# Wo's sums issued behind head 5, silu repeated by transpositions, and four LayerNorm tiles on ScalarE

**Profiler page.** The page is one execution under the profiler, slowest core; times in us unless marked ns, Lnnn a source line. Parts: engine busy times, 40 slices in busy tenths (PEclk is TensorE's granted clock), DMA queues, the critical chain, the costliest instruction groups (busy, mean ns, idle before and its releaser), DMA issues.

```text
span 169.9 us, 2506 instructions
## 1 busy us (share of the span) xinstructions
PE 161.7 (95%) x848; PEld 126.7 (75%) x848; DVE 116.3 (68%) x272; ACT 83.5 (49%) x178; POOL 97.7 (58%) x123
## 2 busy tenths in 40 slices
PE   6999999899999988999999999999999999999992
PEld 2565588788577653565488898898988989889992
DVE  3756589965989875366125799677666677667763
ACT  3034574699868465358111881643542515437620
POOL 3677789799901393509952269999244292537000
PEclk9999999999999999999999999999999999999999
DMA  6999969899999999973001950000101010010105
GB/s 172 294 373 405 418 270 417 291 208 214 212 193 251 249 240 259 344 237 123 0 8 29 405 233 21 0 0 2 66 0 62 2 62 4 3 58 0 62 0 185
DMA packets 7811, 27.07 MB, mean 159 GB/s; under 512 B 1628, under 2 KB 1904, under 8 KB 5880
## 3 DMA queue, kind: packets, MB, share of 16 engines
q1 hardware_dynamic: 6648, 20.63, 32.5%
q0 software_dynamic: 864, 6.29, 18.5%
q10 hardware_dynamic: 288, 0.01, 0.1%
HBM read 24.78 MB, written 2.14 MB: 158 GB/s over the span
## 4 chain that ended last, share of the span: by engine, by line
PE 58%; DMA 28%; POOL 5%; SPq 3%; DVE 2%; issue 1%; DVEq 0%; ACT 0%
PE bank L1220 26%; DMA wosum<-wo_dram 14%; DMA ring<-wmod_dram 8%; DMA ring<-wq_dram 6%; PE bank L1236 5%; PE bank L1238 5%; PE bank L1237 5%; PE bank L1199 4%; PE bank L1148 3%; PE bank L1257 3%; PE bank L1127 2%; SPq L302 2%; POOL gate_rep L466 2%; POOL WQ L423 2%; POOL ring L466 1%
## 5 line engine op out<-in xcount | busy, mean ns | idle before, releaser
L1148 PE MATMUL bank<-HT,WQ 128*128 128x512 f32 x192 | 48.4, 400 | 0.8 <-ACT HT L562 0.7
L1148 PEld LDWEIGHTS bank<-HT,WQ 128*128 128x128 f32 x192 | 35.0, 188 | 12.1 <-issue 3.5
L562 ACT ACTIVATE bank<-bank,mods 128x128 f32<-128x128 f32 (+1 forms) x39 | 17.0, 485 | 20.8 <-PE bank L1127 19.5
L1220 PE MATMUL bank<-MW_hi,ql 128*128 128x512 f32 x64 | 25.0, 391 | 0.0
L1236 PE MATMUL bank<-WQ,HT 128*128 128x328 f32 x64 | 21.2, 331 | 0.0
L1238 PE MATMUL bank<-WQ,HT 128*128 128x328 f32 x64 | 20.0, 313 | 0.0
L605 ACT ACTIVATE et<-bank,bqs 128x512 f32<-128x512 f32 x16 | 11.0, 687 | 16.9 <-PE bank L1148 16.5
L844 DVE SCALAR_TENSOR_TENSOR sig<-bank,bqs,et 128x512 f32<-128x512 f32 x16 | 11.9, 747 | 10.4 <-ACT et L607 10.3
L964 DVE TENSOR_TENSOR et<-bank,gate_rep 128x512 f32<-128x512 f32 x8 | 5.5, 690 | 14.5 <-PE bank L1220 14.5
L389 POOL TENSOR_SCALAR rs<-mv 128x1 f32<-128x1 f32 (+2 forms) x11 | 2.6, 241 | 21.7 <-DVE mv L755 21.4
L1237 PE MATMUL bank<-HT 128*128 128x328 f32 x48 | 15.0, 312 | 0.0
(11 more groups left out here) (158 smaller groups left out, 358.3 us busy)
## 6 DMA issues: line engine op xcount, KB each, us to landing
wosum<-wo_dram POOLq DMA_DIRECT2D x6, 1024.0 KB, 12.2
ring<-wmod_dram SPq DMA_DIRECT2D x4, 1024.0 KB, 12.8
x_sb<-x_dram SPq DMA_DIRECT2D x8, 256.0 KB, 7.5
ring<-wmod_dram SPq DMA_DIRECT2D x4, 512.0 KB, 8.7
wosum<-wo_dram SPq DMA_DIRECT2D x2, 1024.0 KB, 11.7
ring<-rscr SPq DMA_DIRECT2D x2, 1024.0 KB, 5.3
out_dram<-x_sb SPq DMA_DIRECT2D x7, 256.0 KB, 2.0
ring<-fw_dram SPq DMA_DIRECT2D x2, 655.0 KB, 9.8
```

The source lines that it names most:

```text
L562: return act.activation(dst, src, ACT.Identity, bias=shift, scale=scale)
L1148: ins = pe.matmul(q_bank(u)[:, :], WQ[:, w, h, k, :], HT[:, b, half, k, :], start=(half == 0 and k == 0 and w == 0), stop=(half == 1 and k ...
L1220: ins = pe.matmul(o_bank(t)[:, :], lhs, MW[w][:, h, :], start=(h == 0 and a == 0 and w == 0), stop=(h == HEADS - 1 and a == 1))
```

**Starting point.**

| what | value |
|---|---|
| median of 3 runs | 171.3 us (170.75 to 171.47) |
| profiled execution: its own time, its span | 171.79 us, 169.9 us |
| TensorE busy | 161.7 us, 95% of the span, granted clock at 9 tenths or more in all slices |
| VectorE, ScalarE, GpSimd busy | 116.3, 83.5, 97.7 us |
| first query matmul starts | 12.94 us |
| first accumulating load of Wo issued by GpSimd | 31.10 us |
| Wo's accumulating loads, 1 MB each | 6, median 12.2 us from issue to landing |
| first fold matmul starts | 64.41 us |
| all waits of TensorE that the view of waits lists | 5.0 us |

**Computes.**

```python
mod = (_silu(c) @ wmod).reshape(c.shape[0], 6, 1, -1)
sa, ca, ga, sb, cb, gb = (mod[:, i] for i in range(6))
ga = (2 * (ga >= 0) - 1) * jnp.maximum(jnp.abs(ga), 0.25)      # gb likewise
h = _layernorm(x) * (1 + ca) + sa
# attention, for every 4th of 32 query heads (8 in all, 128 wide)
sig_q = jax.nn.elu(h @ Wq.T + bq) + 1.0
num = jnp.einsum('bshd,hde->bshe', sig_q, M)
den = jnp.einsum('bshd,hd->bsh', sig_q, z)[..., None] + EPS
out_heads = jnp.repeat(num / den, G, axis=2)                  # G = 4
x = x + ga * (out_heads.reshape(b, s, H * D) @ Wo.T)
h = _layernorm(x) * (1 + cb) + sb
# feed-forward: dense base, router over 15 outputs, rank-16 experts
x = x + gb * (base_out + lora)
```

**Patch.**

- `silu_row` on TensorE writes its four blocks with transpositions instead of matmuls against the identity.
- LayerNorm 1 of tiles 1, 3, 6 and 7 moves from VectorE to ScalarE (as scale and shift, the shift coming from a new small GpSimd operation). On ScalarE, tiles 1 and 3 stand ahead of the copies of the silu rows.
- TensorE's order at the start: tile 0 is transposed ahead of the first piece's rows, tile 2 ahead of that piece's transposition, and the second piece's rows go behind the first two query matmuls.
- GpSimd issues the first two accumulating loads of Wo behind head 5 of its Wq work (before: behind head 7). The plain loads of Wo go ahead of the third modulation slice in the DMA queue. The later accumulating loads are interleaved with the shift products in another order, and the loads of `mod4` and of `fbias` wait for one accumulating load more than before.

```diff
--- before.py
+++ after.py
@@ -55,6 +55,7 @@
 ITEMS = ["mod0", "mod1", "wq0", "wq1", "mod2", "mod3", "mod4", "mod5", "fw0", "fw1", "rb0", "rb1"]
 LB_AT = 3 * HID
 GROWS = (B + 1) * KC
+ACT_LN1 = (1, 3, 6, 7)
 
 
 def build(nc, x_d, c_d, wmod_d, wq_d, bq_d, z_d, wo_d, m_d, fw_d, lb_d, fb_d, map_d, out_d):
@@ -210,6 +211,7 @@
         gate_out, gate_in = ([sem(f"{w}{g}") for g in range(2)] for w in ("gate_out", "gate_in"))
         st_ready, var_ready, rstd_ready, shift_ready = sem("st_ready"), sem("var_ready"), sem("rstd_ready"), sem("shift_ready")
         full_dve = sem("full_dve")
+        hn_act, shift1_ready = sem("hn_act"), sem("shift1_ready")
         hn_ready, t_done, full_ready, hi_ready, lo_ready = sem("hn_ready"), sem("t_done"), sem("full_ready"), sem("hi_ready"), sem("lo_ready")
         piece_in = [sem(f"piece_in{j}") for j in range(KC)]
         piece_done, piece_row_ready, pieceT_done, piece_ready = (
@@ -319,15 +321,15 @@
                 sp.dma_start(x_sb[:, t, :], x_d[t]).then_inc(x_in[t], 16)
             load("wq1")
             sp.dma_start(zin[:, :], z_d).then_inc(z_in, 16)
+            for a in range(2):
+                sp.dma_start(wosum[:, 4 * a:4 * a + 4, :], wo_d[0][:, a]).then_inc(wo_in[0][a], 16)
             load("mod2")
             sp.dma_start(mT[:, :, :], m_d).then_inc(m_in, 16)
             sp.dma_start(mapi[:, :], map_d.broadcast_to([P, NR])).then_inc(map_in, 16)
-            for a in range(2):
-                sp.dma_start(wosum[:, 4 * a:4 * a + 4, :], wo_d[0][:, a]).then_inc(wo_in[0][a], 16)
             load("mod3")
-            sp.wait_ge(wo_in[2][0], 16)
+            sp.wait_ge(wo_in[2][1], 16)
             load("mod4")
-            sp.wait_ge(wo_in[2][1], 16)
+            sp.wait_ge(wo_in[3][0], 16)
             sp.dma_start(fbias[:, :], fb_d.broadcast_to([P, FW])).then_inc(bias_in, 16)
             for name in ("mod5", "fw0", "fw1"):
                 load(name)
@@ -396,8 +398,15 @@
                 pool.tensor_scalar(rs[:, 1, 2, t:t + 1], mv[:, 1, t, 0:1], -1.0, rs[:, 1, 1, t:t + 1], ALU.mult,
                                    ALU.mult).then_inc(shift_ready, 1)
 
-            rstd(0, 0, 0, 2)
-            rstd(1, 0, 2, TPB)
+            def shift1(t):
+
+                pool.wait_ge(rstd_ready, min(t // 2 + 1, 3))
+                pool.tensor_scalar(rs[:, 0, 2, t:t + 1], mv[:, 0, t, 0:1], -1.0, rs[:, 0, 1, t:t + 1], ALU.mult,
+                                   ALU.mult).then_inc(shift1_ready, 1)
+
+            for i in range(2):
+                rstd(i, 0, 2 * i, 2 * i + 2)
+                shift1(2 * i + 1)
 
             def part(i, h):
 
@@ -456,6 +465,10 @@
                 wq_lo(h)
                 if h == 5:
                     rstd(2, 0, TPB, TILES)
+                    shift1(6)
+                    shift1(7)
+                    wo_add(1, 0)
+                    wo_add(1, 1)
             def shift_product(n):
 
                 k, b = divmod(n, B)
@@ -463,16 +476,17 @@
                     landed(pool, "mod3")
                     pool.wait_ge(srow_ready, B)
                     pool.wait_ge(piece_ready, KC)
+                    pool.wait_ge(raw_ready, 3)
                 pool.tensor_tensor(shift_part(k, b), turned("mod3", k), srow[:, b, :], ALU.mult).then_inc(prod_ready, 1)
 
-            wo_add(1, 0)
-            wo_add(1, 1)
-            for n in range(4):
+            for n in range(2):
                 shift_product(n)
             wo_add(2, 0)
-            for n in range(4, 8):
+            for n in range(2, 5):
                 shift_product(n)
             wo_add(2, 1)
+            for n in range(5, 8):
+                shift_product(n)
             wo_add(3, 0)
             wo_add(3, 1)
             for n in range(1, HEADS, 2):
@@ -666,6 +680,13 @@
                 act.activation(sm[:, t % 2, 0, 0:NR], ffn_bank(t)[1][:, FB + ER:FB + ER + NR], ACT.Exp,
                                bias=sms[:, t % 2, 0, 0:1], accum_out=sms[:, t % 2, 0, 1:2]).then_inc(rexp_ready, 1)
 
+            def ln1_apply(t):
+                act.wait_ge(shift1_ready, ACT_LN1.index(t) + 1)
+                act.activation(ln_tile(t), x_sb[:, t, :], ACT.Identity, bias=rs[:, 0, 2, t:t + 1],
+                               scale=rs[:, 0, 1, t:t + 1]).then_inc(hn_act, 1)
+
+            ln1_apply(1)
+            ln1_apply(3)
             for b in range(B):
                 silu_row(b)
             act.wait_ge(mask_ready, 1)
@@ -689,6 +710,9 @@
                 if u == 12:
                     gate_row(0)
                 exp_q(u)
+                if u == 3:
+                    ln1_apply(6)
+                    ln1_apply(7)
                 for n in LN1_STEPS.get(u, ()):
                     ln1_chunk(n)
                 if 11 <= u < 15:
@@ -890,10 +914,8 @@
                     for i in range(2):
                         dve.tensor_tensor(sct[:, :, i * B:(i + 1) * B], cin[:, :, :], ce[:, 2, :, :], ALU.mult).then_inc(silu_ready, 1)
             apply(0)
-            apply(1)
             apply(2)
             piece_evac(0)
-            apply(3)
             piece_finish(0)
             piece_evac(1)
             ln1_full(0)
@@ -923,9 +945,9 @@
                     oneh_table()
                 if u == 11:
                     gate_cols(0)
-                if u in (3, 4):
-                    apply(2 * u - 2)
-                    apply(2 * u - 1)
+                if u == 3:
+                    apply(4)
+                    apply(5)
                 if u == 8:
                     dve.memset(rfull[:, :], 0.0).then_inc(rfull_zero, 1)
                     dve.wait_ge(rfull_zero, 1)
@@ -1101,13 +1123,15 @@
 
                 pe.wait_ge(silu_ready, 2)
                 for k in range(KC):
-                    ins = pe.matmul(ps_main[b][:, k * P:(k + 1) * P], sct[:, k, b:b + 1].broadcast_to([P, P]), ident[:, :],
-                                    start=True, stop=True, skip_group_check=True)
+                    ins = pe.transpose(ps_main[b][:, k * P:(k + 1) * P], sct[:, k, b:b + 1].broadcast_to([P, P]), ident[:, :])
                 ins.then_inc(srow_done, 1)
 
             def ln1_transpose(t):
 
-                pe.wait_ge(hn_ready, t + 1)
+                if t in ACT_LN1:
+                    pe.wait_ge(hn_act, ACT_LN1.index(t) + 1)
+                else:
+                    pe.wait_ge(hn_ready, t + 1 - sum(a < t for a in ACT_LN1))
                 if t >= TPB:
                     pe.wait_ge(lo_ready, KC)
                 if t == 0:
@@ -1118,7 +1142,7 @@
                 ins.then_inc(t_done, 1)
 
             def ln2_transpose(t):
-                pe.wait_ge(hn_ready, TILES + t + 1)
+                pe.wait_ge(hn_ready, TILES - len(ACT_LN1) + t + 1)
                 if t == 0:
                     pe.wait_ge(den_sb, 2)
                 else:
@@ -1265,15 +1289,16 @@
                 pe.matmul(ps_main[0][:, :], ident[:, :], ident[:, 0:1].broadcast_to([P, S]), start=True, stop=True)
             for b in range(B):
                 silu_row(b)
+            ln1_transpose(0)
             piece_rows(0)
-            ln1_transpose(0)
             ln1_transpose(1)
+            ln1_transpose(2)
             piece_transpose(0)
-            ln1_transpose(2)
             ln1_transpose(3)
-            piece_rows(1)
             for k in range(KC):
                 query(0, 0, (k,))
+                if k == 0:
+                    piece_rows(1)
                 if k < KC - 1:
                     piece_transpose(k + 1)
                 query(1, 0, (k,))
```

**Forecast.** TensorE was taken to lead nearly the whole kernel, so only its waits and own work count. The start's +1.0, tiles 6 and 7's -0.6 and the folds' -1.5 sum to -1.1 us: 170.3 us, range 169.3 to 171.6.

**Effect.** New time over old: 1.0149, so slower.

The changed kernel took 173.43 us in the median, beside 171.03 us for the kernel before in the same comparison: a ratio of 1.0149, 95% interval 1.0111 to 1.0188. It is slower by about 2.4 us. Medians are over all executions of a kernel, while ratios leave out those that a disturbance had slowed. The profiled execution took 173.45 us, with a span of 171.7 us (before: 171.79 and 169.9 us). The mean granted clock of TensorE was 0.988 to 0.990 in three of the six executions, the profiled one among them (173.45, 173.83 and 174.38 us), and 0.996 to 0.999 in the other three (172.84, 172.86 and 173.40 us).

What follows compares the result with a forecast made beforehand.

Steps and rivals of the forecast that it cites:

- a gain of 1.5 us on the first fold: At the folds: TensorE's 1.5 us wait for Wo's sum should vanish, as the chain starts earlier and mod4 no longer competes.
- The prediction's counter-case: Earlier accumulating loads collide with mod3, shift products slip, fold wait stays: 172.2 us; slower by over 0.5% given 0.13.
- The chain of loads: Ahead of the folds: the chain ending in Wo's sum was to start some 3 us earlier.
- the second piece's rows behind the first query matmuls: Start: these rows move to about 13.5 us, evacuation about 1.3 us later, TensorE waits in first queries; charged 1.1 us.
- the 1.1 us saved: Start: transpositions halve the 2.17 us of silu rows; the 1.1 us mostly does not reach the end.
- allowed 0.1 us: Start: gain counted at the first query matmul, which waits for ScalarE, free only at about 12 us as before.
- For tiles 6 and 7 the prediction took 0.6 us: At tiles 6 and 7: TensorE's 0.6 us wait for VectorE's normalisation goes.
- The two waits together: Gains claimed from VectorE's normalisation at tiles 6 and 7 (0.6 us) and Wo's sum at the folds (1.5 us).

**Why the prediction was wrong.**

The prediction was 170.3 us, a gain of about 1 us; the kernel took 173.43 us beside 171.03, a loss of 2.4 us.

**The main cause: a gate product of VectorE held behind GpSimd's products.** GpSimd forms eight shift products (two SBUF inputs each), and VectorE forms gate products, also with two SBUF inputs. When both are due, VectorE's lasts until about 0.5 us behind GpSimd's back-to-back run: it lasted 5.55 us in the changed kernel instead of 0.69 us, and TensorE stood 2.3 us for the query result queued behind it. With GpSimd's last three products cut to one column and all else as changed, the product took 0.91 us and the kernel 171.24 us, 2.2 us less; between the executions of both with a mean granted clock of 0.996 or more it is 2.0 us (170.87 beside 172.86). With the gate products moved one unit later, the wait shrank to 1.18 us and the kernel took 171.74 us, while the same move in the kernel before changed nothing (171.24 beside 171.26 us). With Wo's part of the change alone on the kernel before, the product lasted 4.74 us and TensorE waited 1.58 us. With the products cut, GpSimd issued the same load of Wo beside the gate product, and the traffic went on, so these aren't the holder. The Trainium skill, in "GPSIMD Engine Reference", section "Specifications", says that GpSimd's SBUF interfaces are shared with VectorE, with contention for VectorE instructions that have two SBUF inputs or run in a 2-port mode. The traces agree: 5.55 us beside GpSimd's products, 0.91 us without them.

**Why GpSimd's run ended later.** The first two accumulating loads take 2.0 us of GpSimd's time ahead of its work on heads 6 and 7, which ended at 35.48 us instead of 31.16; with Wo's part alone on the kernel before it ended at 33.19, so the other 2.3 us come with the rest of the change, above all with the late start. Then, by a wait that the change added, GpSimd waits 2.0 us for three gate products of VectorE, the first of which was itself held (1.80 us) behind that work. What this wait alone costs isn't shown: in the kernel with the gate products moved, the shift products began at 37.20 us, and what came last there was the third modulation slice. In the changed kernel they began at 37.48 us instead of 34.36, and with two loads among them instead of one ended at 49.33 instead of 45.55. The hold was there before the change too, 3.22 us long, and ended just in time.

**The step that failed.** The prediction priced the earlier accumulating loads only as a gain of 1.5 us on the first fold. This is the term put at nothing: what GpSimd's shifted work does to VectorE, which cost a wait of 2.26 us. The prediction read GpSimd's work for its transfers, not for which VectorE instruction it would stand beside. The row of 3.22 us for a product whose like took 0.69 us was in the trace of the kernel before, and it was the warning. The prediction's counter-case named the slip of the shift products but expected the damage at the first fold. (Its 172.2 us comes out only from the profiled execution's 171.79 us; from the median of 171.3 its terms give 171.7.) At the fold the wait did vanish, as predicted. The chain of loads started 1.65 us earlier (29.45 instead of 31.10 us), not 3, and TensorE came 1.9 us later than before, held up upstream. But with the gate products moved and the rows ahead again the fold began at 62.00 us, 2.4 us earlier than before, and found the sum there too.

**The start: right mechanism.** The prediction said that the second piece's rows behind the first query matmuls would cost about 1.1 us. With the gate products moved in both, the kernel with the rows behind the queries took 171.74 us and the one with the rows ahead 170.47 us: 1.3 us, and in their traces, both at full clock, the steady queries started at 20.40 and 19.05 us. That is a good size. Left out was what idle stretches can do to TensorE's clock. In the profiled execution of the changed kernel, two idle stretches of 1.08 and 0.55 us were followed by about 3 us at half clock, and the steady queries started at 21.76 us, 1.36 us later than in the kernel with only the gate products moved, which had the same stretches and kept its clock. It doesn't happen in every execution: those of the changed kernel with a mean granted clock of 0.988 to 0.990 had a median of 173.83 us, those with 0.996 or more 172.86 us. So by these three and three the clock is worth about 1 us of the loss where it falls, and 1.8 us of loss remain without it. Why it fell in one and not in another is open. The Trainium skill, in "TensorE: Matmul & The Clock Gate", section "Part 1: The HAM clock gate", says that a monitor of TensorE's recent activity sets its clock to 2.4 or 1.2 GHz. The trace agrees in kind, with 1.00 before the fall and 0.50 behind it.

**A second fall hid the start's cost.** In the kernel with the rows alone put back ahead, the start was 2.06 us earlier (19.70 instead of 21.76 us), yet the kernel took 173.84 us. Behind the wait of 2.41 us for VectorE the clock was at half, and eight query matmuls took 3.66 instead of 2.12 us. With the gate products moved as well, the wait went and the kernel took 170.47 us, 3.4 us less. So one hold can cost its own length and the slow matmuls behind it.

**The silu rows.** The prediction said that the 1.1 us saved would mostly not reach the first query matmul, and allowed 0.1 us. They halved as said (2.17 to 1.10 us), and the first query matmul came 0.87 us earlier. So 0.1 us was too little, and its reason failed: ScalarE was not busy until about 12 us but began the first full value at 11.15 us, instead of 12.01. That tile 3 came earlier isn't the reason (its statistics began at 6.62 instead of 7.29 us): with Wo's part alone on the kernel before they began at 6.59 us, and the first query matmul still started at 12.96. The size is less sure, since in the kernel before with only the gate products moved, whose start is the same too, it started at 12.49 us.

**The gains were sized from one execution.** For tiles 6 and 7 the prediction took 0.6 us, and the wait went. That wait was itself such a hold: in the kernel before, two of VectorE's normalisations lasted 2.31 us beside GpSimd's work on Wq, and 1.01 us where GpSimd issued Wo's loads instead. But 48 query matmuls behind it took 11.52 us instead of 11.15, and 11.17 us with Wo's part alone, so some 0.35 us is given back. It goes to another hold, in the timeline of the changed kernel:

```profile
34.15 1.33 POOL L432 TENSOR_TENSOR WQ<-ring,WQ 128x512 fp32r<-128x512 f32 x1
34.23 1.80 DVE L861 SCALAR_TENSOR_TENSOR bank<-ring,gate_rep 128x512 f32<-128x512 f32 x1
...
37.19 0.63 ACT L621 ACTIVATE et<-et 128x512 f32<-128x512 f32 x1
...
38.38 0.74 DVE L868 SCALAR_TENSOR_TENSOR sig<-bank,bqs,et 128x512 f32<-128x512 f32 x1
```

ScalarE's part of that query result was ready at 37.82 us, as long behind the first of the 48 matmuls (4.4 us) as in the kernel before; VectorE came to it only at 38.38 us, behind a gate product of 1.80 us (before: 0.77). For Wo's sum it took 1.5 us; in the kernel before with only the gate products moved, and the same loads, the wait was 0.5 us. The two waits together were expected to give 2.1 us. With the gate products moved and the rows ahead again, what was left of the change gave 0.7 us by the medians (170.47 beside 171.16), with a ratio of 0.9976 and an interval of 0.9939 to 1.0013 that doesn't exclude zero. The spans of the two profiled executions differ by 2.5 us (167.4 and 169.9), which shows how little one pair of executions says.

**What to carry to other kernels.**

When work of GpSimd is moved in time, look up which VectorE instructions with two SBUF inputs (here also the normalisations, with one) will stand beside it, above all those queued ahead of a result that TensorE needs; an instruction several times as long as its like in the trace is such a hold already. Where TensorE leads, price an idle hole by its length and, as a second case, by the matmuls behind it at half clock. A wait read from a single execution is a sample: a term that rests on it needs a range of its own.

**What the runs showed of the hardware.**

- A VectorE instruction with two SBUF inputs beside back-to-back products of GpSimd was not merely slowed: it lasted until about 0.5 us behind GpSimd's last product (5.55, 4.99, 4.74, 3.81, 3.22 and 2.74 us in six kernels; 0.69 us alone). A gap of 0.25 us between two of GpSimd's products didn't let it end (changed kernel, 44.69 to 44.94 us); gaps of 0.58 and 0.83 us did, with Wo's part alone on the kernel before and with only the rows put ahead again (products of 0.82 and 1.40 us). Nor did it help to start first: in the latter kernel the product of 4.99 us started 0.33 us ahead of GpSimd's next one. GpSimd kept its own step of 1.25 us. VectorE instructions with an input in PSUM ran at their usual length beside the same products (0.75 us at 43.68 us).
- The clock fell to half behind idle stretches of TensorE of 1.08 and 0.55 us close together, and behind one of 2.41 us. It did not always do so: in the changed kernel's profiled execution the wait of 2.26 us was followed by matmuls at full clock (2.12 us for eight), and with the gate products moved in the changed kernel the stretches of 1.07 and 0.55 us were, too.
- Two of VectorE's normalisations (one large input each, in SBUF) were held as well: 2.31 us beside GpSimd's work on Wq, 1.01 us beside its issuing of two of Wo's loads.
